# Layer 1's router inside the attention: logit copy between the exponentials, norm factors in three parts, tokens one tile later

**Profile.** One profiled execution on the slowest core, in us unless ns is written; L12 is line 12 of the kernel. 1 busy time (PEld: TensorE's weight loads), 2 busy tenths in 40 slices (PEclk: granted clock), 3 DMA queues, 4 the chain that ended last, 5 costly groups with the idle time before them and its releaser, 6 DMA issues.

```text
span 1589.5 us, 26382 instructions
## 1 busy us (share of the span) xinstructions
PE 1352.3 (85%) x9414; PEld 838.7 (53%) x9415; DVE 873.4 (55%) x1758; ACT 501.6 (32%) x1075; POOL 545.3 (34%) x528
## 2 busy tenths in 40 slices
PE   6999999999937999999995799898998328999970
PEld 3666666665634555555553455565655314666640
DVE  4566666527571000000004699999999594555536
ACT  2333333322112222222221333343433213444430
POOL 4233130301012111111111166767676324555540
PEclk9999999999958999999997899999998558999995
DMA  9200010030080000000004500000010501222226
GB/s 279 62 20 19 19 28 19 2 104 27 21 288 24 23 23 23 26 20 26 23 17 131 178 20 20 20 20 20 20 31 1 178 2 60 79 76 79 79 80 183
DMA packets 62413, 94.10 MB, mean 59 GB/s; under 512 B 6672, under 2 KB 43352, under 8 KB 62352
## 3 DMA queue, kind: packets, MB, share of 16 engines
q1 hardware_dynamic: 53040, 67.81, 13.6%
q0 software_dynamic: 9312, 25.44, 5.3%
HBM read 75.59 MB, written 17.63 MB: 59 GB/s over the span
## 4 chain that ended last, share of the span: by engine, by line
PE 60%; DVE 27%; issue 5%; DMA 3%; SPq 2%; POOL 1%; ACT 1%; DVEq 0%; POOLq 0%; ACTq 0%
PE PS L1793 7%; PE PS L2002 7%; PE PS L1805 7%; PE PS L1834 7%; DVE head_max L1322 5%; DVE work L1298 4%; PE PS L1521 3%; PE PS L1683 3%; PE PS L1437 3%; PE PS L1448 3%; DVE work L1299 3%; PE PS L1671 2%; PE PS L1582 2%; PE PS L1542 2%; DVE arena L1329 2%
## 5 line engine op out<-in xcount | busy, mean ns | idle before, releaser
L499 POOL TENSOR_TENSOR arena<-arena,head_sum 121x800 f32<-121x800 f32 (+1 forms) x96 | 185.5, 1953 | 121.9 <-DVE head_sum L1306 121.4
L366 POOL DMA_INDIRECT work<-tokens,token_of_row x97 | 94.2, 971 | 273.0 <-PE PS L1780 257.7
L1233 DVE TENSOR_TENSOR work<-work,PS 128x512 f32<-128x512 f32 x32 | 22.0, 688 | 233.4 <-PE PS L1805 233.4
L373 POOL DMA_INDIRECT pairs_y<-work,pair_of_row x97 | 95.7, 987 | 142.9 <-ACT work L721 142.0
L938 DVE TENSOR_REDUCE neg_max<-PS 100x2 f32<-100x722 f32 x128 | 114.7, 907 | 53.7 <-PE PS L1521 52.6
L1793 PE MATMUL PS<-arena,work 128*128 x516 | 130.5, 385 | 0.0
L2002 PE MATMUL PS<-arena,work 128*128 x260 | 123.9, 599 | 0.0
L1805 PE MATMUL PS<-arena,work 128*128 x256 | 121.5, 596 | 0.0
L1834 PE MATMUL PS<-arena,work 128*128 x256 | 115.1, 592 | 0.0
L1437 PE MATMUL PS<-arena 128*128 128x361 f32 x256 | 97.0, 515 | 18.6 <-DMA arena<-in_ctx_t 9.9
L1521 PE MATMUL PS<-arena 32*100 32x361 f32 x512 | 107.6, 499 | 3.5 <-DVE neg_max L938 1.7
(11 more groups left out here) (282 smaller groups left out, 2538.9 us busy)
## 6 DMA issues: line engine op xcount, KB each, us to landing
arena<-in_L_ffn_w SPq DMA_DIRECT2D x40, 512.0 KB, 8.7
arena<-in_ctx_t SPq DMA_DIRECT2D x32, 361.0 KB, 3.0
arena<-in_L_ffn_wg SPq DMA_DIRECT2D x8, 1024.0 KB, 8.1
arena<-pairs_y SPq DMA_DIRECT2D x8, 800.0 KB
arena<-in_L_ffn_w SPq DMA_DIRECT2D x16, 256.0 KB, 8.9
tokens<-arena SPq DMA_DIRECT2D x8, 400.0 KB
work<-pairs_y SPq DMA_DIRECT2D x16, 200.0 KB
arena<-in_L_xattn_w SPq DMA_DIRECT2D x2, 1024.0 KB, 9.7
```

The source lines that it names most:

```text
L373: nc.gpsimd.indirect_dma_start(out=YS[l], out_offset=bass.IndirectOffsetOnAxis(ap=PAIR[:, i:i + 1], axis=0), in_=wk(3584 + (i % 2) * D, D) ...
L499: nc.gpsimd.tensor_tensor(e, e, r.to_broadcast([kn, H, TQ // 2]), ALU.mult).then_inc(sem("p_done1"), 1)
```

**Starting point.**

| What | Value |
|---|---|
| Time, median of 3 runs | 1594.48 us (1593.47 to 1598.95) |
| The profiled execution: its own time, its span | 1591.27 us, 1589.5 us |
| Busy share of the span: PE, DVE, ACT, POOL | 85%, 55%, 32%, 34% |
| 960 to 1000 us (attention of layer 1): busy PE, DVE, ACT, POOL | 36.25, 38.39, 13.51, 25.17 of 40 us |
| L1299, DVE add of 121x400, in an ordinary tile and in a tile with factors | 0.58 us, 2.15 us |
| L525 and L535, POOL power of 100x4, each | 1.04 us |
| The first nine of variance1's ten operations (L516 to L524) | 3.10 us |
| L525 and the next three (L532 to L534) | 1.04 + 1.35 us |
| The rest of factors1 (L535 to L540), to the next multiply | 2.69 us |

**Reference program.**

```python
energy = einsum('bhqd,bhkd->bhqk', Qh, Kh) * scale
attn = softmax(energy, axis=1)                       # over heads
x = x + tanh(g_xattn[1]) * (einsum('bhqk,bhkd->bhqd', attn, Vh) ... @ Wo_w.T + Wo_b)
# the x of the last layer norm goes into the routed part:
xn = xf * rsqrt(mean(xf * xf) + EPS) * norm_scale
logits = xn @ wg + bg                                # 16 experts
vals, idx = top_k(logits, 4)
gates = softmax(vals)
...                                                  # the experts that a token chose
x = x + tanh(g_ffn[1]) * routed(layernorm(x))
```

**Patch.** GpSimd's norm factors, made in one tile as ten operations before the third chunk's multiply and nine behind it, become three parts: nine operations behind the third multiply of tile 4, 8 or 12, four behind the first multiply of the next tile, six behind that tile's third multiply. The scaling, transposing and logits of a tile's tokens come one tile later, so that tokens 9 to 11 (before: 10 and 11) have their logits behind the loop. ScalarE's logit copy stands between the two exponentials of the third chunk, no longer behind them. The counters of the two layers' blocks are merged into one each (not shown, as are the renamed waits).

```diff
@@ -500,10 +500,12 @@
                             sem("p_done1"), 1)
                     if ch == 1 and more:
                         blockdiag(1, b + 2, par, wait)
-                    if ch == 1 and q is not None:
-                        variance1(q)
-                if q is not None:
-                    factors1(q)
+                    if ch == 2 and b in (4, 8, 12):
+                        variance1(b // QUAD - 1)
+                    if ch == 0 and b in (5, 9, 13):
+                        rstd1(b // QUAD - 1)
+                    if ch == 2 and b in (5, 9, 13):
+                        factors1(b // QUAD - 1)
 
             half = CST[0:TQ, C_HALF:C_HALF + 1].to_broadcast([TQ, QUAD])
 
@@ -522,16 +524,21 @@
                 link(nc.gpsimd.tensor_scalar(rs, rs, 1.0 / D, None, ALU.mult))
                 link(nc.gpsimd.tensor_tensor(var, rs, var, ALU.add))
                 link(nc.gpsimd.tensor_scalar(rs, var, EPS, None, ALU.add))
+
+            def rstd1(q):
+
+                t = bass.ds(q * QUAD, QUAD)
+                var, rs = MV[0:TQ, t, 1], RS[0:TQ, t]
                 link(nc.gpsimd.tensor_tensor(rs, rs, half, ALU.pow))
+                link(nc.gpsimd.tensor_tensor(var, var, rs, ALU.mult))
+                link(nc.gpsimd.tensor_tensor(var, var, rs, ALU.mult))
+                link(nc.gpsimd.tensor_scalar(var, var, EPS, None, ALU.add))
 
             def factors1(q):
 
                 t = bass.ds(q * QUAD, QUAD)
                 nmean, var, rs = MV[0:TQ, t, 0], MV[0:TQ, t, 1], RS[0:TQ, t]
                 fa, fb, fc, fd = (ST6[0:TQ, t, c] for c in range(4))
-                link(nc.gpsimd.tensor_tensor(var, var, rs, ALU.mult))
-                link(nc.gpsimd.tensor_tensor(var, var, rs, ALU.mult))
-                link(nc.gpsimd.tensor_scalar(var, var, EPS, None, ALU.add))
                 link(nc.gpsimd.tensor_tensor(var, var, half, ALU.pow))
                 link(nc.gpsimd.tensor_tensor(fa, rs, var, ALU.mult))
                 link(nc.gpsimd.tensor_tensor(fb, nmean, fa, ALU.mult))
@@ -543,7 +550,7 @@
             first_blockdiags(1)
             pool.wait_ge(sem("tg_ready"), 1)
             for b in range(NT):
-                head_weights(b, b % 2, True, b + 2 < NT, b // QUAD - 1 if b in (4, 8, 12) else None)
+                head_weights(b, b % 2, True, b + 2 < NT)
             rstd(11 + NQ, 3 * QUAD, QUAD)
 
             pool.wait_ge(sem("ln_var"), 12 + NQ)
@@ -764,6 +771,8 @@
                         act.wait_ge(sem("pv_done1"), 3 * (b - 1) + ch + 1)
                     act.wait_ge(sem("neg_done1"), 3 * b + ch + 1)
                     nc.scalar.activation(EH[ch][0:kn, 2:4, :], PS[0:kn, 2:4, 0:N4], ACT.Exp).then_inc(sem("psum_exp1"), 1)
+                    if ch == 2 and te is not None:
+                        logit_copy(te)
                     act.wait_ge(sem("sub_done1"), 6 * b + 2 * ch + 2)
                     nc.scalar.activation(EH[ch][0:kn, 0:2, :], EH[ch][0:kn, 0:2, :], ACT.Exp).then_inc(sem("exp_done1"), 1)
                     if ch == 0 and not last:
@@ -774,8 +783,6 @@
                         v_evac1(b + 1, 1 - par, 1, 7)
                     if ch == 2 and not last:
                         v_evac1(b + 1, 1 - par, 2, 6)
-                    if ch == 2 and te is not None:
-                        logit_copy(te)
                     if ch == 2 and tn is not None:
                         act.wait_ge(sem("fac_ready"), fac)
                         token_norm(tn)
@@ -804,12 +811,15 @@
                 w = GW[:, c, E0:E0 + E1]
                 nc.scalar.activation(w, w, ACT.Identity, scale=COLS[:, 16 + c:17 + c]).then_inc(sem("gw_scaled"), 1)
             for b in range(NT):
-                attn1(b, b % 2, b == 0, b == NT - 1, b - 6 if b > 5 else None, b - 5 if b > 4 else None,
-                      (b - 5) // QUAD + 1)
+                attn1(b, b % 2, b == 0, b == NT - 1, b - 7 if b > 6 else None, b - 6 if b > 5 else None,
+                      (b - 6) // QUAD + 1)
+            token_norm(10)
             token_norm(11)
-            act.wait_ge(sem("t1_done"), 11)
-            nc.scalar.activation(UT[:, :, 10 * TQ:12 * TQ], PS[:, 6, 0:4 * TQ].rearrange("p (c t) -> p c t", c=KD),
-                                 ACT.Identity).then_inc(sem("t1_evac"), 1)
+            for i, (t, n, bank) in enumerate([(9, 2, 6), (11, 1, 3)]):
+                act.wait_ge(sem("t1_done"), 10 + i)
+                nc.scalar.activation(UT[:, :, t * TQ:(t + n) * TQ],
+                                     PS[:, bank, 0:2 * n * TQ].rearrange("p (c t) -> p c t", c=KD),
+                                     ACT.Identity).then_inc(sem("t1_evac"), 1)
             o_evac(1, NT - 1, 1)
 
             for c in range(KD):
@@ -1364,11 +1374,11 @@
             link(nc.vector.tensor_scalar(rs, rs, TG[0:TQ, 3:4], None, ALU.mult))
             link(nc.vector.scalar_tensor_tensor(out=fd, in0=mean, scalar=-1.0, in1=rs, op0=ALU.mult, op1=ALU.mult))
             nc.vector.tensor_scalar(fc, rs, 1.0, None, ALU.add).then_inc(sem("fac_ready"), 1)
-            dve.wait_ge(sem("l1_out"), 10)
+            dve.wait_ge(sem("l1_out"), 9)
             dve.wait_ge(sem("in_ffw"), 16 * 6)
-            link(nc.vector.tensor_tensor(wk(0, 10 * E1)[0:TQ].rearrange("p (t e) -> p t e", e=E1), LG[0:TQ, 0:10],
-                                         GB[0:TQ, E0:E0 + E1].unsqueeze(1).to_broadcast([TQ, 10, E1]), ALU.add))
-            route(1, TOP1, E1, NB1, W1, PS[:, 2, 0:6 * E1])
+            link(nc.vector.tensor_tensor(wk(0, 9 * E1)[0:TQ].rearrange("p (t e) -> p t e", e=E1), LG[0:TQ, 0:9],
+                                         GB[0:TQ, E0:E0 + E1].unsqueeze(1).to_broadcast([TQ, 9, E1]), ALU.add))
+            route(1, TOP1, E1, NB1, W1, PS[:, 2, 0:7 * E1])
             dve.wait_ge(sem("x_scaled"), NT)
             for i in range(4):
                 onehot(1, i, i, None)
@@ -1960,20 +1970,21 @@
 
             pe.wait_ge(sem("gw_scaled"), 2)
             for b in range(NT):
-                attn1(b, b % 2, b == 0, b == NT - 1, 16 * ((b + 1) // 2 + 1), b - 6 if b > 5 else None,
-                      b - 6 if b > 6 else None)
-            pe.wait_ge(sem("l1_out"), 10)
+                attn1(b, b % 2, b == 0, b == NT - 1, 16 * ((b + 1) // 2 + 1), b - 7 if b > 6 else None,
+                      b - 7 if b > 7 else None)
+            pe.wait_ge(sem("l1_out"), 9)
             values1(NT - 1, 1, 0)
-            pe.wait_ge(sem("xn_out"), 12)
-            for c in range(KD):
-                for t in (10, 11):
-                    ins = nc.tensor.transpose(PS[:, 6, (2 * c + t - 10) * TQ:(2 * c + t - 9) * TQ],
-                                              XN[0:TQ, t, c * P:(c + 1) * P], IDN[0:TQ, 0:TQ])
-            ins.then_inc(sem("t1_done"), 1)
+            pe.wait_ge(sem("psum_exp1"), 3 * NT)
+            for t, n, bank in [(9, 2, 6), (11, 1, 3)]:
+                pe.wait_ge(sem("xn_out"), t + n)
+                for c in range(KD):
+                    for i in range(n):
+                        ins = nc.tensor.transpose(PS[:, bank, (n * c + i) * TQ:(n * c + i + 1) * TQ],
+                                                  XN[0:TQ, t + i, c * P:(c + 1) * P], IDN[0:TQ, 0:TQ])
+                ins.then_inc(sem("t1_done"), 1)
             values1(NT - 1, 1, 1)
             pe.wait_ge(sem("t1_evac"), 11)
-            pe.wait_ge(sem("psum_exp1"), 3 * NT)
-            tail_logits((10, 11))
+            tail_logits((9, 10, 11))
             values1(NT - 1, 1, 2)
             pe.wait_ge(sem("wo_added1"), NT)
             wo_proj(1, NT - 1, 1)
...
```

More of the change, by code:

```diff
@@ L383, in blocks_io @@
                 for i in range(nb - 2):
-                    pool.wait_ge(sem(f"xt_done{l}"), i + 1)
+                    pool.wait_ge(sem("xt_done"), NB0 * l + i + 1)
                     fetch(i + 2)
@@ L488, in _, with head_weights @@
                 rstd(11 + q, q * QUAD, QUAD)
-            def head_weights(b, par, wait, more, q=None):
+            def head_weights(b, par, wait, more):
                 for ch, (k0, kn) in enumerate(KCH):
@@ L707, in xt_evac @@
             def xt_evac(l, i, par):
-                act.wait_ge(sem(f"xt_done{l}"), i + 1)
+                act.wait_ge(sem("xt_done"), NB0 * l + i + 1)
                 if l:
@@ L714, in xt_evac @@
                     ins = nc.scalar.activation(wk(512 + par * D, D), PS[:, 4, 0:D], ACT.Identity)
-                ins.then_inc(sem(f"xt_evac{l}"), 1)
+                ins.then_inc(sem("xt_evac"), 1)
             def y_evac(l, i, par, wait):
@@ L1091, in route @@
                 dve.wait_ge(sem("logit_done"), l + 1)
-                t0 = 10 if l else 0
+                t0 = 9 if l else 0
                 link(nc.vector.tensor_tensor(v3(L)[:, t0:NT], v3(logit_ps),
@@ L1226, in onehot @@
                 nc.vector.tensor_copy(OHX[0:96, slot, :], OHB[0:96, bass.ds(i, 1)].to_broadcast([96, P])).then_inc(
-                    sem(f"oh_ready{l}"), 1)
+                    sem("oh_ready"), 1)
             def blocks0(i, par, more):
```

(12 more changed lines are left out.)

**Estimate beforehand.** The prediction took VectorE to set the pace in layer 1's attention. A gain of 3 x (4.06 - 1.0) = 9.2 us, with nothing to 1 us lost at the tail, led to 1585.0 us, range 1580.5 to 1590.0 us.

**Outcome.** Change in run time: -0.46%.

The changed kernel takes 1581.65 us as a median (1579.06 to 1590.78), the kernel before, run beside it, 1591.25 us (1587.11 to 1598.95): a ratio of 0.9954, 95% interval 0.9936 to 0.9971, or about 7.3 us less.

What follows compares the result with a forecast made beforehand.

Steps and rivals of the forecast that it cites:

- VectorE sets the pace: Layer 1's attention: VectorE has no gaps worth naming; an ordinary tile takes 20.16 us, one with norm factors 24.22 us.
- Lateness of the multiply is the mechanism: Layer 1's third-chunk multiply starts late behind the variance chain, lasts 4.50 us, not 3.76; VectorE's add 2.15 us, not 0.58.
- The parts' lengths: GpSimd's gaps of 2.74 us behind multiplies: parts last 3.10, 2.4 and 2.7 us, only the first overruns, by about 0.4 us.
- What is left a group of four tiles: Layer 1's attention: some slowing of VectorE's adds by the small operations, 1.0 us a group left of 4.06 us.
- The way to a slower kernel that the prediction named: All three GpSimd parts overrun; three late multiplies a group cost about 2.1 us each, giving 1601 us; chance of slower 0.04.
- Logit copy and later tokens: Logit copy ahead of an exponential frees TensorE, not the limit; later tokens cost nothing to 1 us at the tail.

**Why the prediction was right on the direction and the cause, and where its sum was off.**

The prediction was 1585.0 us, in a range of 1580.5 to 1590.0 us, with a gain of 9.2 us; the kernel took 1581.65 us, against 1591.25 us for the kernel before run beside it, and the ratio of 0.9954 makes the gain about 7.3 us. That the time came out 3.4 us below the forecast with a smaller gain is the starting point's doing: the forecast started from 1594.48 us, the median of three runs of the kernel before, and eleven runs gave 1591.25 us. The 9.6 us between the two medians lie near the forecast gain by luck: a second series of the changed kernel took 1586.53 us, 5.1 us less than the kernel before in the same comparison. The loop, where the change acts, gained 7.02 and 6.84 us in two traces, measured against one of the kernel before, and that sum is what the steps are judged by.

**The main cause.** GpSimd's norm factors no longer hold back the weight multiplies as far as they did, and VectorE's adds of the heads collide less with them. In the loop of layer 1's attention VectorE's two long adds took 98.0 us in place of 105.8 us, with a third add 0.6 us longer, and the loop 307.05 us in place of 314.07 us. With the factors alone put back where they were, the time was 1591.57 us against 1591.6 us of the kernel before (the 95% interval of the ratio is 0.9983 to 1.0029), and the loop from tile 1 on took 295.58 us against 295.80 us. So nothing else in the change brings a gain that shows.

**VectorE sets the pace: right.** Between tile 1 and tile 14 it waits for nobody in either kernel, and in the tile with factors it was its own instructions that grew: its two long adds took 10.37 us there, against 6.52 us in an ordinary tile, 3.85 of the 4.07 us by which that tile was longer. The granted clock of TensorE was 0.93 to 0.96 in the three tiles with factors and 1.00 in the same tiles of the changed kernel. It is not the cause: where a multiply was delayed alone, tiles at 0.92 and at 1.00 grew alike.

**Lateness of the multiply is the mechanism: right, and shown alone.** With a wait that only delays one multiply by 2.06 us in six tiles that have no factors, each of these tiles grew by 1.77 us, and the kernel took 1595.98 us against 1586.53 us. (Late is what begins more than 0.55 us behind the start of the reciprocal that it needs, the distance in an ordinary tile.) A multiply on time lies beside the head maximum, the subtraction and the first part of one add; one late by 2 us lies beside two adds. The adds read two operands in SBUF, and one of 121x400 takes 0.57 us alone and 2.15 us beside the multiply. The maximum (1.76 us) and the subtraction (1.06 us for a pair), which read PSUM, are as long with the multiply beside them as without.

The Trainium skill states this in "SBUF — State Buffer", section "Who interferes with whom": "A DVE instruction with two SBUF inputs contends with a GpSimd instruction that reads SBUF". The trace agrees, by the add's 2.15 us and the subtraction's 1.06 us. By the section "SBUF: two separate sides" of the same page of the Trainium skill, whichever of two such instructions starts first keeps the shared port pair for its whole length, and the other waits. The trace agrees as far as it goes: the add's 1.58 us of waiting fit inside one multiply of 1.89 us.

**The parts' lengths: this step missed.** The prediction took the three parts at 3.10, 2.4 and 2.7 us, as their operations lasted in the old place, against a gap of 2.74 us, and so only the first was to overrun, by 0.4 us. In the new place they took 3.84, 2.34 and 3.46 us, and all three multiplies behind them came late, by 1.06, 0.58 and 0.68 us. In the old place the two powers lay beside VectorE's reciprocal, head maximum and subtraction, and the first operation beside an add of 119x400 (0.77 us); in the new one the first operation and a power lie beside adds of 121x800 (1.58 and 1.67 us) and are stretched: the first operation took 0.95 us where it had taken 0.53 us, the power 1.78 us where it had taken 1.04 us. The adds beside them took 1.58 and 1.67 us, against 1.67 us in an ordinary tile, so VectorE does not pay for the small operations themselves but for the multiply that they make late. The middle part was on its estimate, yet the multiply behind it was late, because the multiply before it had begun 1.06 us late and lasted 4.61 us, not 3.75 us.

**What is left a group of four tiles: 1.0 us was allowed for, 1.7 us measured.** A pair of tiles with factors fell from 24.23 + 20.16 us to 20.90 + 21.13 us, by 2.36 us, and three groups make the 7.0 us. The 2.36 us stand where the prediction had 4.06 - 1.0 = 3.06 us; three times the difference, 2.1 us, is what the forecast gain of 9.2 us had too much. The sum of lateness in a group fell from 4.75 to 2.3 us, by half, and was not taken away.

**The way to a slower kernel that the prediction named** was that all three parts overrun their gaps, so that three multiplies a group come late at about 2.1 us each, for 1601 us. All three did come late, but by 0.6 to 1.1 us, and together they cost about 1.7 us a group.

**Logit copy and later tokens: right, both worth nothing that shows.** With the copy put back behind the exponentials the loop took 306.67 us and the kernel 1582.78 us. The last tile up to the start of its final addition to x took 34.09 us before, and 35.55 and 34.06 us in two traces of the changed kernel; in the longer of the two the granted clock over the tile's first 20 us was 0.51, nearly all at 1.2 GHz, against 0.74 in the shorter one and before. The run with the copy put back, which has the later tokens too, lies between, with 34.53 us at 0.67. So the tile's difference goes with the clock and not with the added scalings.

**What to carry to other kernels.**

When two engines slow each other, look at what each runs beside, not only at how busy it is: GpSimd had a third of its time free here, and the gain came from having its multiply start while the busy engine reads PSUM. Small work belongs where its end leaves the next large operation on time, and its length must be taken with the neighbours that it will have in the new place. One trace can differ from the next of the same kernel by more than the gain (spans of 1588.9 and 1581.5 us here), so compare the stage in which a change acts, and let several runs decide the whole.

**What was not expected.**

A GpSimd power of 100x4, 1.04 us beside VectorE's reductions, took 1.37 and 1.78 us beside its adds, in each of the three groups: an operation on four columns is stretched beside them too. That they are the cause was not tried alone.

Multiplies that come about 2 us late cost at nearly one rate: 1.77 us for 2.06 us in the run with the wait alone, and 4.06 us for 4.75 us in a tile with factors before, 0.86 us per us in both. Shorter lateness does not keep to it. A group of the changed kernel paid 1.7 us for 2.3 us, 0.73 us per us, and by the adds beside them single multiplies went further apart: 0.58 us late cost 0.3 us, 0.68 us late cost 0.7 us. The length of the delay alone does not give the price.

The stages that the change does not touch moved more than thought. The start of layer 1's loop lay between 899.44 and 905.35 us in six traces. In the last tile TensorE had no matmul for 3.7 us in both traces of the changed kernel (2.73 us before), and was then granted 1.2 GHz for a stretch of varying length (a mean clock of 0.51 in one trace and 0.74 in the other over 20 us, and 0.74 before). What decides the length of that stretch was not tried.
